# The last stage of an attention and mixture-of-experts block: row sums on TensorE in PSUM, scaling by ScalarE

**Trace summary.** One profiled execution on the slowest core, in us unless ns is written; L12 is line 12 of the kernel. 1 busy time (PEld: TensorE's weight loads), 2 busy tenths in 40 slices (PEclk: granted clock), 3 DMA queues, 4 the chain that ended last, 5 costly groups with the idle time before them and its releaser, 6 DMA issues.

```text
span 909.4 us, 17808 instructions
## 1 busy us (share of the span) xinstructions
PE 782.3 (86%) x5402; PEld 463.2 (51%) x5402; DVE 571.8 (63%) x1259; ACT 476.5 (52%) x978; POOL 375.9 (41%) x504
## 2 busy tenths in 40 slices
PE   4639999999899997999999999987998699999800
PEld 4413444444344553344454555333776599999800
DVE  3259877777877795777797887872250144444357
ACT  0300666756766663666666665665453355555401
POOL 2200234221352444243354543254777255555553
PEclk9955799999999999799999999989999699999955
DMA  5161422453222543122453000042111122222172
GB/s 107 36 172 43 134 70 66 119 155 101 76 68 77 153 130 92 50 60 78 132 144 94 16 2 3 1 133 102 51 53 54 46 72 65 71 68 76 30 205 72
DMA packets 87410, 74.41 MB, mean 82 GB/s; under 512 B 10080, under 2 KB 81515, under 8 KB 84898
## 3 DMA queue, kind: packets, MB, share of 16 engines
q1 hardware_dynamic: 80386, 63.83, 25.3%
q0 software_dynamic: 4544, 8.47, 2.9%
q10 hardware_dynamic: 2400, 1.11, 0.7%
HBM read 36.88 MB, written 36.93 MB: 81 GB/s over the span
## 4 chain that ended last, share of the span: by engine, by line
PE 72%; DVE 7%; ACT 6%; DMA 5%; issue 4%; POOL 3%; SPq 1%; ACTq 1%; DVEq 0%; POOLq 0%
PE bank L1183 15%; PE bank L1292 14%; PE bank L1276 12%; PE bank L1384 8%; PE bank L1402 7%; ACT probs L1042 4%; PE bank L1187 3%; POOL routed_rows L884 3%; DMA QK<-qk_parts 2%; PE bank L1330 2%; PE bank L1158 2%; PE bank L1340 2%; PE bank L1302 2%; PE bank L1376 1%; DMA probs<-in_kb 1%
## 5 line engine op out<-in xcount | busy, mean ns | idle before, releaser
L1508 DVE TENSOR_REDUCE rowmax<-bank 128x1 f32<-128x512 f32 (+3 forms) x608 | 363.4, 656 | 111.9 <-PE bank L1187 67.8
L1042 ACT ACTIVATE probs<-bank 128x512 f32<-128x512 f32 (+1 forms) x608 | 301.0, 594 | 113.0 <-PE bank L1276 111.3
L1183 PE MATMUL bank<-QK 72*128 72x512 bf16 (+3 forms) x768 | 223.2, 350 | 19.1 <-DMA QK<-qk_parts 18.3
L1276 PE MATMUL bank<-QK 75*128 75x512 bf16 (+3 forms) x768 | 211.4, 338 | 18.8 <-ACT probs L1042 10.5
L1292 PE MATMUL bank<-probs,vg 128*32 128x512 f32 (+3 forms) x1536 | 149.8, 507 | 1.5 <-POOL probs L913 1.5
L913 POOL TENSOR_SCALAR_AFFINE_SELECT probs<-probs 128x512 f32<-128x512 f32 x128 | 82.3, 653 | 134.8 <-ACT probs L1042 124.9
L1183 PEld LDWEIGHTS bank<-QK 72*128 72x128 bf16 x768 | 69.0, 100 | 132.5 <-DVE rowmax L1508 55.7
L1276 PEld LDWEIGHTS bank<-QK 75*128 75x128 bf16 x768 | 72.5, 101 | 101.2 <-ACT probs L1042 61.5
L958 POOL DMA_INDIRECT routed_results<-QK x78 | 76.7, 983 | 81.5 <-DVE QK L1796 68.3
L1187 PE MATMUL bank<-maskb,identb 128*128 128x128 bf16 (+2 forms) x352 | 90.9, 258 | 0.0
L850 POOL TENSOR_SCALAR gparts<-gmax 128x32 bf16<-128x32 f32 x16 | 4.7, 293 | 192.4 <-DVE gmax L1515 192.4
(11 more groups left out here) (191 smaller groups left out, 790.4 us busy)
## 6 DMA issues: line engine op xcount, KB each, us to landing
routed_rows<-empty_row SPq DMA_DIRECT2D x48, 390.0 KB, 4.2
QK<-qk_parts SPq DMA_DIRECT2D x96, 192.0 KB
qk_parts<-parts SPq DMA_DIRECT2D x16, 384.0 KB, 2.7
QK<-routed_rows SPq DMA_DIRECT2D x39, 130.0 KB, 2.2
QK<-routed_results SPq DMA_DIRECT2D x16, 256.0 KB, 5.2
v_all<-in_down_w SPq DMA_DIRECT2D x8, 256.0 KB, 4.9
probs<-in_up_w SPq DMA_DIRECT2D x1, 2048.0 KB, 7.7
out<-QK SPq DMA_DIRECT2D x8, 256.0 KB, 2.3
```

The source lines that it names most:

```text
L1042: act.activation(pr4[:, u % PR, h:h + pack(w), 0:w], exp_bank[XBANK[nx][0]][:, 0:w * pack(w)].rearrange("p (h t) -> p h t", h=pack(w)), AC ...
L1183: m = mm(bank[:, w * n:w * n + w], QS4[0:KA, q % NG, h0 + n, P * i:P * i + P], KS4[0:KA, q % NG, h0 + n, c0:c0 + w], start=n == 0 or not d ...
L1276: m = mm(exp_bank[bank][:, w * n:w * n + w], KS4[0:KB, q, h + n, P * j:P * j + P], QS4[0:KB, q, h + n, t0:t0 + w], start=True, stop=True)
L1508: dve.tensor_reduce(rowmax[:, q % 2, h0:h0 + nh, i, c0 // CH], row_bank[RBANK[NR * (q % NG) + f][0]][:, 0:w * nh].rearrange("p (h s) -> p ...
```

**Old kernel.**

| what | value |
|---|---|
| median of 3 runs (lowest to highest) | 914.65 us (910.97 to 914.98) |
| profiled execution: its own time | 911.14 us |
| profiled execution: span | 909.4 us |
| busy in the span: PE / DVE / ACT / POOL | 782.3 / 571.8 / 476.5 / 375.9 us |
| last matmul of the slot stage ends | 861.6 us |
| first load of results issued | 867.4 us |
| first operation of the last stage starts | 871.24 us |
| last operation of the last stage ends (DVE, adds x) | 904.98 us |
| PE busy and granted clock, 800 to 862 us | 61.57 us, 1.00 |
| PE busy and granted clock, 862 to 871 us | 0.00 us, 0.68 |
| PE busy and granted clock, 871 to 909 us | 0.00 us, 0.50 |
| ACT, its two activations of a chunk (128x128 each) | 0.69 us |
| DVE, multiply by the inverse, 128x256, in the last three chunks | 0.40, 0.40 and 0.42 us |
| DVE, addition of x, 128x512 | 0.69 us |

**Reference program.**

```python
...
    combined = jnp.einsum('teh,te->th', eo * 0.1, w)
    shared = (jax.nn.gelu(xf @ sw_up + sb_up, approximate=False) @ sw_down + sb_down) * 0.1
    out = (shared + combined).reshape(b, s, h)
    out = out / (jnp.max(jnp.abs(out), axis=-1, keepdims=True) + 1e-06)
...
    x = x + gb * _L0_ffn_ref(h, ...)
```

**Change tried.** TensorE multiplies the identity by the shared rows of all chunks into one PSUM bank per chunk, and adds both routed results to it as they are loaded. VectorE reduces the row maxima out of PSUM, ScalarE scales all four rows out of PSUM, and VectorE multiplies by the gates and adds x. GpSimd's two operations and VectorE's sum and scaling are gone.

```diff
         @block.gpsimd
-            for m in range(NC + 1):
-                if m < NC:
-                    pool.wait_ge(results_loaded[m], 32)
-                    a = acc[:, 4 * m:4 * m + 4, :]
-                    pool.tensor_tensor(a, a, routed[:, 0, 4 * m:4 * m + 4, :], ALU.add).then_inc(rank0_added, 1)
-                if m >= 1:
-                    n = m - 1
-                    pool.wait_ge(summed, n + 1)
-                    pool.tensor_tensor(fin[:, n, :, :], acc[:, 4 * n:4 * n + 4, :],
-                                       gates[:, 1, n // 2:n // 2 + 1, :].broadcast_to([P, 4, D]), ALU.mult)\
-                        .then_inc(gated, 1)
         @block.scalar
             for m in range(NC):
                 act.wait_ge(inverted, m + 1)
-                act.wait_ge(gated, m + 1)
-                for t in range(2, 4):
-                    ins = act.activation(fin[:, m, t, :], fin[:, m, t, :], ACT.Copy, scale=amax_inv[:, m % 2, t:t + 1])
+                for t in range(4):
+                    ins = act.activation(fin[:, m, t, :], ps[m][:, D * t:D * t + D], ACT.Copy,
+                                         scale=amax_inv[:, m % 2, t:t + 1])
                 ins.then_inc(scaled, 1)
         # tensor engine
+            pe.wait_ge(slot_weighted, NS + 2)
+            for m in range(NC):
+                mm(ps[m][:, :], ident[:, :], acc[:, 4 * m:4 * m + 4, :].rearrange("p n d -> p (n d)"),
+                   start=True, stop=False)
+            for m in range(NC):
+                pe.wait_ge(results_loaded[m], 32)
+                for r in range(2):
+                    last = mm(ps[m][:, :], ident[:, :],
+                              routed[:, r, 4 * m:4 * m + 4, :].rearrange("p n d -> p (n d)"),
+                              start=False, stop=(r == 1))
+                last.then_inc(summed, 1)
         @block.vector
             for m in range(NC + 1):
+                cc = m % 2
                 if m < NC:
-                    cc = m % 2
-                    dve.wait_ge(rank0_added, m + 1)
-                    sums = acc[:, 4 * m:4 * m + 4, :]
-                    dve.tensor_tensor(sums, sums, routed[:, 1, 4 * m:4 * m + 4, :], ALU.add).then_inc(summed, 1)
                     dve.wait_ge(summed, m + 1)
-                    dve.tensor_reduce(amax[:, cc, :], sums, AX.X, ALU.max, apply_absolute_value=True)\
-                        .then_inc(fin_step, 1)
+                    dve.tensor_reduce(amax[:, cc, :], ps[m][:, :].rearrange("p (n d) -> p n d", n=4), AX.X, ALU.max,
+                                      apply_absolute_value=True).then_inc(fin_step, 1)
...
                 if m >= 1:
-                    n, cc = m - 1, (m - 1) % 2
+                    n = m - 1
+                    dve.wait_ge(scaled, m)
+                    dve.tensor_tensor(fin[:, n, :, :], fin[:, n, :, :],
+                                      gates[:, 1, n // 2:n // 2 + 1, :].broadcast_to([P, 4, D]), ALU.mult)\
+                        .then_inc(gated, 1)
                     dve.wait_ge(gated, m)
-                    dve.tensor_tensor(fin[:, n, 0:2, :], fin[:, n, 0:2, :],
-                                      amax_inv[:, cc, 0:2].unsqueeze(2).broadcast_to([P, 2, D]), ALU.mult)\
-                        .then_inc(scaled_here, 1)
-                    dve.wait_ge(scaled_here, m)
-                    dve.wait_ge(scaled, m)
                     dve.tensor_tensor(fin[:, n, :, :], fin[:, n, :, :], x_sb[:, 4 * n:4 * n + 4, :], ALU.add)\
                         .then_inc(fin_done, 1)
```

More of the change, by code:

```diff
@@ L577, in adaln_block @@
         summed = sem("summed")
-        rank0_added = sem("rank0_added")
         scaled = sem("scaled")
-        scaled_here = sem("scaled_here")
         gated = sem("gated")
```

**Outcome.** Change in run time: -1.3%.

| what | before | changed |
|---|---|---|
| median (lowest to highest), us | 913.55 (910.97 to 914.98) | 901.27 (899.08 to 905.24) |
| profiled execution: its own time / span, us | 911.14 / 909.4 | 900.85 / 898.6 |
| first operation on loaded results starts | 871.24 | 872.82 |
| last addition of x ends | 904.98 | 895.89 |
| between the two: the last stage | 33.74 | 23.07 |

The ratio is 0.9874, 95% interval 0.9831 to 0.9916: 1.3% faster. That is 11.5 us of 913; the two medians differ by 12.3 us. In the profiled executions the last stage is 10.67 us shorter, and what follows VectorE's last addition is 1.2 us shorter in device time. The stage began 1.6 us later, as the work ahead of it did: GpSimd's last scatter started at 866.70 us and not at 865.15.

A forecast was written before the change was run, and what follows sets the result against it. VectorE was taken to bound the last stage: 873.3 + 8 x 2.4 + 1.6 = 894.1 against 904.98, 10.9 us less. 914.65 - 10.9 = 903.8, the profiled execution would give 900.2; forecast 903 us, range 899 to 908.

The forecast's parts named there:

- Waits beside GpSimd: Last stage, middle chunk: about 1.4 of VectorE's 4.17 us is not work; its 128x4 add and 128x256 multiply end with GpSimd operations.
- VectorE's new list: Last stage: VectorE keeps reduction, tiny add, reciprocal, multiply by the gates and add of x, 2.4 us a chunk.
- TensorE's price: Last stage sums on TensorE: 512 columns cost 0.95 us, two results 1.9 us a chunk, less than VectorE's 2.4.
- its clock: TensorE before the loads: eight shared-row matmuls, 7.6 us, should keep the clock up; chunk 0 can be reduced at 873.3.
- The last chunk's exposed scaling: End of last stage: ScalarE's scaling hides behind VectorE except in the last chunk, which adds 1.6 us.
- The tail of stores stays: After VectorE's last addition: the stores' tail remains as before, so only the stage's 10.9 us are saved.
- The other side: TensorE's clock stays at half: 3.8 us a chunk, stage ends at 905.8, kernel 915.5 us, slightly slower; chance of slower 0.02.

**Why the prediction was right, and where its terms were off.**

The change made the kernel 12.3 us faster by the medians (913.55 to 901.27 us), where 903 us, range 899 to 908, had been forecast. The main cause is that VectorE, which bounds the last stage before and after, spends 2.32 us on a chunk instead of 4.17 us, and 1.4 of these 1.85 us were waits beside GpSimd operations that read SBUF. The stage became 10.7 us shorter, the time behind it 1.2 us.

**Waits beside GpSimd: the larger part, right.** The prediction said that about 1.4 of the 4.17 us weren't work, as VectorE's tiny addition and its multiply each ended when a GpSimd operation ended. The addition did, within 0.03 us; the multiply ended 0.29 us after one, so it waited and then still had work to do. The size holds. The addition went from 0.61 to 0.16 us, and the multiply had taken 1.35 us beside GpSimd and 0.40 without it: 0.45 + 0.95 = 1.4 us. The other 0.45 us of the 1.85 us gained is a shorter list. With two GpSimd operations that read SBUF put back on unused buffers, and VectorE's own list untouched, a chunk took 3.84 us, the stage 34.03 us (23.07 in the changed kernel, 33.74 before), and the kernel was back at 0.9966 of the time before: 8.4 of the 11.5 us of the gain were gone. With memsets in their place a chunk stayed at 2.32 us.

**VectorE's new list: right.** Forecast 2.4 us a chunk, measured 2.32. The prediction counted on TensorE and ScalarE taking the rest of the work; that matters. With GpSimd idle but the sums on VectorE, a chunk took 3.76 us, and the stage was only 3.4 us shorter than before.

**TensorE's price: right, its clock: wrong.** A matmul of 512 columns was put at 0.95 us; the eight over the shared rows took 7.13 us, 0.89 each. The prediction also said that these matmuls should keep the clock up until the loads come, and that the first chunk could be reduced 2.1 us after its load. They ended 1.86 us ahead of the first load. In the profiled execution the granted clock fell from 1.00 to 0.50 within a microsecond of the engine's resuming, and stayed there for about 3 us. The first sum took 3.07 us. VectorE then waited 1.26 us for the second chunk, which the sum had not counted at all. With TensorE given work through the wait the clock stayed at 1.00 and the first sum took 1.92 us, but VectorE still waited 1.21 us for the second chunk, whose loads were only just landing. Two other executions with the same matmuls kept the full clock after pauses of 1.74 and 1.81 us, and their stage took 22.2 us: the clock's fall was worth about 0.8 us. What decides whether it falls stays open.

**The last chunk's exposed scaling: mis-sized.** 1.6 us were added for it; measured nothing. The prediction let VectorE wait for the last chunk's scaling, but VectorE still had the multiply and the addition of the chunk before to do then. ScalarE's four activations took 1.14 us, forecast 1.3, and ran beside these two. VectorE's last multiply followed at once (894.48, ScalarE done at 894.43).

**These errors cancelled.** The stage was forecast at 894.1 - 871.2 = 22.9 us and measured 23.07: about 1.0 and 1.3 us too little for the first two chunks, 1.6 too much for the last scaling, and 8 x 0.08 = 0.6 too much for VectorE's list. That the stage came out within 0.2 us is luck; that VectorE's list of 2.4 us a chunk would set it is not.

**"The tail of stores stays": wrong by 1.2 us.** Before, the end wasn't set by the stores: the last one had moved its bytes 2.4 us ahead of it. GpSimd's last multiply ended at 902.65 and the span 6.75 us later. In the changed kernel GpSimd's last operation lies 30.9 us before the end of the span, and the time behind VectorE's last addition fell from 6.16 to 4.96 us. With one memset of 0.11 us put on GpSimd after VectorE's last addition it rose to 9.01 us, and the span ended 7.0 us after that memset.

**The other side** (the clock at its half level all through, 915.5 us) didn't come: from 878.8 us on, with TensorE busy without a break, the clock was 1.00, and the 32 instructions over the loads took 15.7 us in all.

**What to carry to other kernels.**

Where VectorE bounds a stage, look at whether its two-input operations end when a GpSimd operation that reads SBUF ends. Here 1.4 of 4.17 us a chunk were such waits. That is about what GpSimd's two operations would have cost VectorE itself, an addition and a multiply of 0.7 us each, so by this estimate sharing the elementwise work with GpSimd gave nothing. Move the work to TensorE and ScalarE rather than to VectorE: with ScalarE scaling all rows, the stage gained 3.4 us with GpSimd idle and the sums on VectorE, and 10.7 with the sums on TensorE. Look also at how far GpSimd's last operation lies ahead of the end: here the span never closed less than 6.7 us after it.

**What the runs showed that was not expected.**

- A VectorE operation that waits beside GpSimd's doesn't need its whole length after the wait. It ended 0.02 to 0.03 us after GpSimd's where it had 4 columns, 0.29 us after where it had 256 (0.40 us alone), and 0.54 us after where it had 512 (0.66 us alone). About 0.1 us of each was hidden in the wait.
- A span cannot be read as ending with its last store: in the four kernels in which GpSimd still worked during or behind the last stage, it closed 6.70 to 7.02 us after GpSimd's last operation, a memset of 0.11 us among them; in the three with GpSimd long quiet it closed 2.7 to 2.8 us after VectorE's last addition.
- TensorE's clock fell after pauses of 1.86 and 2.01 us and did not after pauses of 1.74 and 1.81 us, and where it fell, it fell within a microsecond of the resumed work. Four executions don't settle what decides it.
- Executions of one kernel differed by more than this study's smaller effects: 906.19 to 917.26 us in 19 executions of the kernel before on one chip, with the last stage starting anywhere from 866.6 to 877.3 us in the seven traces of different kernels.
